# Attention with a linear kernel on one core: another order of work in the first batch, at each batch boundary and at the end

### Which function is being tuned?

```python
xt = gn(x).reshape(b, c, -1).transpose(0, 2, 1)          # (16, 6400, 256)
q, k, v = split(xt @ qkv_w.T + qkv_b)
k = relu(k + pos_enc); q = relu(q)                       # per head: 6400 x 32
z = 1.0 / (einsum('bic,bc->bi', q, k.sum(axis=1)) + 1e-06)
kv = einsum('bjc,bjd->bcd', k, v)
out = einsum('bic,bcd,bi->bid', q, kv, z)
y = x + (out @ proj_w.T + proj_b)                        # back to (16, 256, 80, 80)
```

### Which lines change?

In the first batch, ScalarE's step has another order (`first_step`), and the addition of the key bias to the position block goes from VectorE (`key_add`) to GpSimd (`pos_add`). The first square root of the normalisation goes ahead of the weights' copy. At the end of each batch but the last, normalising the next batch's first block goes ahead of `key_high`. In the last batch's last step and in `finish`, the queries left over, the key sums and the denominators go ahead of the outputs left over; z is loaded into five places (`z_places`) instead of two, so up to nine blocks ahead of the output; the scaled q has seven places (`u_last_of`) instead of three; two pairs of PSUM banks hold its copies instead of one. The diff, cut:

```diff
+        banks8 = ps("banks8", [P, 8, BLK])
+        psG = banks8[:, 0:2, :]
+        psX = banks8[:, 2:5, :]
+        psT = banks8[:, 5, :]
+        psK = banks8[:, 6:8, :]
+        pairs = (psK, banks8[:, 4:6, :])
...
+        mhl_last = hl_tail[:]
+        u_last_of = [hl[:, 2], hl[:, 3], xt[:].rearrange("p a b i n -> p (a b i n)").rearrange("p (a c n) -> p a c n", a=2, c=CC),
+                     kk[:].rearrange("p a i b n -> p (a i b n)").rearrange("p (a c n) -> p a c n", a=2, c=CC),
+                     hl[:, 0], hl[:, 1], uhl[:]]
+        z_places = [xn[:, 0], xn[:, 1], kt[:], zb[:, 0], zb[:, 1]]
...
+            def load_z_last(t):
+                if t == 0:
+                    sp.wait_ge(t_done, half_no(B - 1, 2 * LAST))
+                    sp.wait_ge(xl_ready, half_no(B - 1, 2 * LAST))
+                elif t == 2:
+                    sp.wait_ge(ks_done, NHB * B)
+                elif t == 3:
+                    sp.wait_ge(u_ready, blk_no(B - 2, LAST))
+                elif t >= 5:
+                    sp.wait_ge(u_ready, blk_no(B - 1, t - 5))
+                sp.wait_ge(z_stored[t // 8], 16 * B)
+                for h in range(HPC):
+                    sp.dma_start(z_places[t % 5][32 * h:32 * h + 32, :, 0:size(t)], z_rows(t)[h].partition_broadcast(HD)).then_inc(
+                        z_last[t % 5], 16)
...
+            store_z(B - 1, 0)
+            for t in range(5):
+                load_z_last(t)
+            store_y(B - 2, LAST - 3)
+            load_last(4)
             store_y(B - 2, LAST - 2)
-            load_last(4)
-            store_z(B - 1, 0)
-            load_zb(B - 1, 0)
-            load_zb(B - 1, 1)
+            store_z(B - 1, 1)
+            load_z_last(5)
             store_y(B - 2, LAST - 1)
             load_last(5)
+            load_z_last(6)
             store_y(B - 2, LAST)
+            load_z_last(7)
             load_last(6)
+            load_z_last(8)
             for t in range(NBLK):
-                if t + 2 == 8:
-                    store_z(B - 1, 1)
-                if t + 2 < NBLK:
-                    load_zb(B - 1, t + 2)
                 store_last(t)
+                if t + 9 < NBLK:
+                    load_z_last(t + 9)
                 if 7 <= t + 5 < LAST:
                     load_last(t + 5)
...
+                if (n, t) == (B - 1, LAST):
+                    return
...
-                u = [hl[:, 1], hl[:, 2], uhl]
-                query_a(n, 0)
+                q2, q1, q0 = LAST - 2, LAST - 1, LAST
+                def free(s, v):
+                    return lambda: pe.wait_ge(s, v)
+                def out_left(t, u, free0, free1):
+                    output(n - 2, t, u, psX[:, 0:2], lambda m: (free0, free1)[m]())
+                pe.wait_ge(q_saved, two_no(n - 1, q2 - 1, 0))
+                query(n - 1, q2, 0, 2)
                 gram(n - 1, NHB - 1)
+                pe.wait_ge(q_saved, two_no(n - 1, q2 - 1, 1))
+                query(n - 1, q2, 1, 0)
                 key_sums(n - 1, psT)
-                out_step(n, 0, uhl)
-                denominators(n - 1, 0, psK[:, 0])
-                query_b(n, 0)
+                pe.wait_ge(q_saved, two_no(n - 1, q2, 0))
+                query(n - 1, q1, 0, 2)
+                pe.wait_ge(kr_ready, NHB * n)
+                denominators(n - 1, 0, psK[:, 0, :])
+                query_to(n - 1, q1, 1, psK[:, 1, :])
+                pe.wait_ge(q_saved, two_no(n - 1, q1, 0))
+                for m in range(CC):
+                    query_to(n - 1, q0, m, psX[:, 2, m * HALF:(m + 1) * HALF])
+                out_left(q2 - 1, uhl, free(q_saved, two_no(n - 1, q2, 1)), free(out_ready, two_no(n - 2, q2 - 2, 1)))
                 kv_product(n - 1, psT)
-                query_a(n, 1)
-                out_step(n, 1, uhl)
+                denominators(n - 1, 1, psK[:, 1, :])
+                out_left(q2, hl[:, 0], free(out_ready, two_no(n - 2, q2 - 1, 0)), free(out_ready, two_no(n - 2, q2 - 1, 1)))
                 m_product(n - 1, psT)
-                query_b(n, 1)
-                denominators(n - 1, 1, psK[:, 1])
-                def tail_free(m):
-                    if m == 0:
-                        pe.wait_ge(q_saved, two_no(n - 1, LAST, 1))
-                output(n - 2, LAST, uhl, psX[:, 0:2], tail_free)
+                out_left(q1, hl[:, 1], free(out_ready, two_no(n - 2, q2, 0)), free(out_ready, two_no(n - 2, q2, 1)))
+                out_left(q0, uhl, free(out_ready, two_no(n - 2, q1, 0)), lambda: None)
...
             def key_add(n, h):
                 s = pos_slot(n, h)
-                dve.wait_ge(pos_landed[s], pos_no(n, h))
                 if first(n):
-                    both = posb[:, s, :].rearrange("p (i n) -> p i n", i=TILES)
-                    v.tensor_tensor(both, both, bk_b[:], ALU.add).then_inc(pos_added, 1)
                     dve.wait_ge(pos_added, h + 1)
+                else:
+                    dve.wait_ge(pos_landed[s], pos_no(n, h))
                 dve.wait_ge(k_done, half_no(n, h))
                 v.tensor_tensor(psK[:, par(n, h), :], psK[:, par(n, h), :], posb[:, s, :], ALU.add).then_inc(kt_ready, 1)
...
+            def first_step(t):
+                x_high_t(0, 2 * t)
+                key_high(0, 2 * t)
+                normalise(0, t + 1)
+                x_high_t(0, 2 * t + 1)
+                key_keep(0, 2 * t)
+                xn_high(0, t + 1)
+                if has_q(0, t):
+                    save_q(*q_at(0, t), 0, 2)
+                key_high(0, 2 * t + 1)
+                key_keep(0, 2 * t + 1)
+                if has_q(0, t):
+                    save_q(*q_at(0, t), 1, 0)
+                if t == 10:
+                    gn_root(1)
             def step(n, t):
+                if first(n) and t < LAST:
+                    first_step(t)
+                    return
                 if t in (1, 3) and not first(n):
                     z_plus(n - 1, t // 2, psX[:, 2])
                 x_high_t(n, 2 * t)
                 if t == 0 and not first(n):
                     g_copy(n - 1)
+                if t == LAST and n + 1 < B:
+                    normalise(n + 1, 0)
+                    xn_high(n + 1, 0)
                 key_high(n, 2 * t)
                 if has_q(n, t):
                     save_q(*q_at(n, t), 0, 2)
                 key_keep(n, 2 * t)
-                nxt = (n, t + 1) if t < LAST else (n + 1, 0)
-                if nxt[0] < B:
-                    normalise(*nxt)
-                    xn_high(*nxt)
+                if (n, t) == (B - 1, LAST):
+                    return
+                if t < LAST:
+                    normalise(n, t + 1)
+                    xn_high(n, t + 1)
...
                 g_copy(n - 1)
-                u_step(n, 0)
-                z_plus(n - 1, 0, psK[:, 0])
-                save_q(*q_at(n, 0), 1, 0)
-                save_q(*q_at(n, 1), 0, 2)
-                u_step(n, 1)
-                save_q(*q_at(n, 1), 1, 0)
-                m_high(n - 1)
-                z_plus(n - 1, 1, psK[:, 1])
+                save_q(n - 1, q2, 1, 0)
+                save_q(n - 1, q1, 0, 2)
+                z_plus(n - 1, 0, psK[:, 0, :])
+                save_from(n - 1, q1, 1, psK[:, 1, :])
+                act.wait_ge(q_done, two_no(n - 1, q0, 1))
+                for m in range(CC):
+                    save_from(n - 1, q0, m, psX[:, 2, m * HALF:(m + 1) * HALF])
+                u_left(q2, hl[:, 0], q_done, two_no(n - 1, 8, 1))
+                u_left(q1, hl[:, 1], q_done, two_no(n - 1, 9, 1))
+                z_plus(n - 1, 1, psK[:, 1, :])
+                u_left(q0, uhl, o_done, two_no(n - 2, q2 - 1, 1))
+                m_high_last()
...
+            gn_root(0)
             act.wait_ge(w_loaded, 16 * 5)
             a(wqk[:, 0, :, :], wqk_raw, ACT.Copy).then_inc(w_high, 1)
-            gn_root(0)
...
+            def pos_add(h):
+                s = pos_slot(0, h)
+                both = posb[:, s, :].rearrange("p (i n) -> p i n", i=TILES)
+                pool.wait_ge(pos_landed[s], pos_no(0, h))
+                g.tensor_tensor(both, both, bk_b[:], ALU.add).then_inc(pos_added, 1)
+            def scale_last(t):
+                pool.wait_ge(z_last[t % 5], 16 * HPC * (t // 5 + 1))
+                g.tensor_tensor(q_of(B - 1, t), q_of(B - 1, t), z_places[t % 5][:, :, 0:size(t)], ALU.mult).then_inc(u_ready, 1)
...
+                if first(n) and t < LAST:
+                    pos_add(2 * t + 2)
+                    xn_low(0, t + 1)
+                    key_sum(0, 2 * t)
+                    if t < LAST - 1:
+                        pos_add(2 * t + 3)
+                    key_sum(0, 2 * t + 1)
+                    return
```

More of the change, by code:

```diff
@@ L105, in build @@
         y_last = [sem(f"y_last{i}") for i in range(8)]
+        z_last = [sem(f"z_last{i}") for i in range(5)]
         x_first = [sem(f"x_first{i}") for i in range(4)]
@@ L211, in q_of @@
         def q_of(n, t):
+            if (n, t) == (B - 1, LAST - 1):
+                return posb[:, 0:CC]
```

(130 more changed lines are left out.)

### Where does the old version spend its time?

One profiled execution on the slowest core, in us unless ns is written; L12 is line 12 of the kernel. 1 busy time (PEld: TensorE's weight loads), 2 busy tenths in 40 slices (PEclk: granted clock), 3 DMA queues, 4 the chain that ended last, 5 costly groups with the idle time before them and its releaser, 6 DMA issues.

```text
span 2770.5 us, 45261 instructions
## 1 busy us (share of the span) xinstructions
PE 2625.4 (95%) x15812; PEld 2230.1 (80%) x15812; DVE 1610.3 (58%) x2525; ACT 1664.1 (60%) x2544; POOL 1929.7 (70%) x1192
## 2 busy tenths in 40 slices
PE   4779999999999999999999999999999999999985
PEld 3667878888887888878888887888888788888864
DVE  5555656656565566656666565565656566655443
ACT  3556656566565656666666665656656566665632
POOL 2436868687676877868687776867768686876842
PEclk9999999999999999999999999999999999999997
DMA  6446878788787887878788787868868787876756
GB/s 223 141 127 196 271 221 259 227 255 252 226 260 222 267 251 225 262 218 263 228 259 262 228 258 225 267 219 259 259 215 263 227 252 234 257 218 202 220 166 183
DMA packets 357471, 642.07 MB, mean 232 GB/s; under 512 B 34432, under 2 KB 55808, under 8 KB 357248
## 3 DMA queue, kind: packets, MB, share of 16 engines
q1 hardware_dynamic: 357248, 639.18, 74.3%
HBM read 519.25 MB, written 119.80 MB: 231 GB/s over the span
## 4 chain that ended last, share of the span: by engine, by line
PE 72%; DVE 10%; ACT 6%; issue 6%; POOL 3%; DMA 2%; SPq 1%; ACTq 0%; DVEq 0%; POOLq 0%
PE psK L514 17%; PE psX L536 15%; PE psX L567 15%; PE psG L526 10%; PE psG L528 5%; PE psT L505 5%; PE psX L553 3%; ACT xn L961 3%; DVE stats L767 2%; DVE psK L784 2%; DVE kk L789 2%; ACT xt L978 1%; POOL hl L1102 1%; POOL q L1120 1%; DVE zt L839 1%
## 5 line engine op out<-in xcount | busy, mean ns | idle before, releaser
L1116 POOL TENSOR_TENSOR kacc<-kacc,kt 128x512 f32<-128x512 f32 x368 | 478.4, 1300 | 380.5 <-ACT kt L990 378.0
L514 PE MATMUL psK<-wqk,hl 128*128 128x256 f32 x4608 | 651.3, 291 | 16.9 <-POOL hl L1102 16.9
L1102 POOL TENSOR_TENSOR hl<-xn,hl 128x512 fp32r<-128x512 f32 x384 | 497.6, 1318 | 243.2 <-ACT hl L973 243.2
L773 DVE TENSOR_TENSOR xt<-psT,xt 128x512 fp32r<-128x512 f32 x400 | 274.7, 687 | 626.9 <-ACT xt L978 626.8
L526 PE MATMUL psG<-kk,xt 128*128 128x512 f32 x1600 | 588.4, 401 | 21.4 <-DVE kk L789 21.4
L536 PE MATMUL psX<-hl,wqk 128*128 128x512 f32 x2304 | 600.4, 396 | 2.2 <-DVE xr L803 2.2
L514 PEld LDWEIGHTS psK<-wqk,hl 128*128 128x128 f32 x4608 | 580.5, 192 | 22.5 <-POOL hl L1102 22.5
L1120 POOL TENSOR_TENSOR q<-q,zb 128x1024 f32<-128x1024 f32 x192 | 461.5, 2404 | 158.3 <-DMA zb<-z_rows 158.3
L567 PE MATMUL psX<-uhl,mhl 128*128 128x512 f32 (+1 forms) x2364 | 557.7, 385 | 11.7 <-DVE uhl L899 11.7
L983 ACT ACTIVATE kk<-psK 128x512 fp32r<-128x512 f32 x400 | 239.8, 600 | 465.3 <-DVE psK L784 459.9
L567 PEld LDWEIGHTS psX<-uhl,mhl 128*128 128x128 f32 x2364 | 435.2, 189 | 103.0 <-DVE uhl L899 12.5
(11 more groups left out here) (112 smaller groups left out, 2354.8 us busy)
## 6 DMA issues: line engine op xcount, KB each, us to landing
zb<-z_rows SPq DMA_DIRECT2D x768, 128.0 KB, 4.4
posb<-pos_plus_bk SPq DMA_DIRECT2D x375, 256.0 KB, 5.4
xs<-in_x SPq DMA_DIRECT2D x184, 512.0 KB, 5.9
xa<-in_x SPq DMA_DIRECT2D x184, 512.0 KB, 6.0
xr<-in_x SPq DMA_DIRECT2D x184, 512.0 KB, 3.9
y<-xr SPq DMA_DIRECT2D x184, 512.0 KB, 6.7
z_rows<-zt SPq DMA_DIRECT2D x32, 256.0 KB, 5.4
posb<-in_pos SPq DMA_DIRECT2D x25, 256.0 KB, 2.8
```

What stands on the lines that cost most here:

```text
L514: last = mm(psK[:, par(n, h), i * C:(i + 1) * C], hl_of(t)[:, a, c, s:s + P], wqk[:, w, c, C:2 * C], start=(j == 0), stop=(j == len(terms) ...
L1102: g.tensor_tensor(hl_of(t)[:, 1, :, s], xn_of(n, t)[:, :, s], hl_of(t)[:, 0, :, s], ALU.subtract).then_inc(xl_ready, 1)
L1116: g.tensor_tensor(both, both, kt[:, par(n, h), :], ALU.add).then_inc(ks_done, 1)
```

### How long did it take before?

| what | value |
|---|---|
| time, median of 3 (lowest to highest) | 2763.82 us (2762.53 to 2765.61) |
| the profiled execution's own time / its span | 2772.32 us / 2770.5 us |
| TensorE matmul (PE) busy | 2625.4 us (95%) |
| VectorE (DVE), ScalarE (ACT), GpSimd (POOL) busy | 58%, 60%, 70% |
| data moved | 642.07 MB, mean 232 GB/s |
| chain that ended last, by engine | PE 72%, DVE 10%, ACT 6%, issue 6%, POOL 3%, DMA 2% |

### Did it help?

Faster: a run takes 3.4% less time than it did.

The kernel became faster, and by more than was forecast: 2667.88 us (median of 4, 2664.9 to 2672.08) against 2763.18 us, a ratio of 0.9656 (95% interval 0.9639 to 0.9673), 95.3 us less. The profiled execution of the changed kernel took 2664.9 us, with a span of 2663.1 us; the span before was 2770.5 us, from an execution some 9 us above the median.

A forecast was written before the change was run, and what follows sets the result against it. TensorE was taken as the limit over most of the run, a ScalarE-VectorE loop in the first batch, and waits for z, then transfers, at the end. 2764 - 23 (first batch) - 37 (end) = 2704 us, range 2682 to 2730.

The forecast's parts named there:

- The end: Last 13 output blocks: with z loaded ahead, transfers become the limit, about 19 MB in about 62 us; 37 us saved.
- The place and mechanism of the first batch: First batch: a ScalarE-VectorE loop, not TensorE, holds a 12.9 us step; moving two additions and the normalisation off it helps.
- Its size: First batch: 2.8 us a step lost to the loop, 1.9 us counted as gained in each of 12 steps, 23 us.
- the floor: First batch: PE's own work, taken from its busy 31.43 of 40 us, is 10.1 us a step.
- The discount for ScalarE: First batch: ScalarE's own sequence becomes nearly as long as PE's, so 1.9 us a step counted instead of 2.8.
- What left the loop: First batch: two additions of 0.78 us and the normalisation of 1.52 us leave the ScalarE-VectorE loop, 3.1 us a step.
- The boundaries: Batch boundaries: the reordering gives little, as PE hardly waits there; no term in the sum.
- The feared case: Last key half of 15 batches: PE waits for ScalarE's 2.6 us, neither end gains, about 2803 us; chance of slower 0.02.

### Why was the prediction too cautious?

The main causes of the 95.3 us are two, and both were measured by putting them back. The first batch is worth 46.0 us: with ScalarE's old order and the addition of the key bias on VectorE put back, the kernel took 2713.85 us instead of 2667.88. The end is worth 33.6 us through z loaded further ahead: with z of the last batch again loaded two blocks ahead, and VectorE's residual again ahead of the next low part, it took 2701.49 us. The sum, taken as if they were independent, is 79.6 us.

The forecast was 2704 us, 60 us less than before: 23 us from the first batch, 37 us from the end, little from the batch boundaries. Point by point:

- **The place and mechanism of the first batch: right.** A loop between ScalarE and VectorE held a step of 12.9 us; the two parts taken off it were the ones named. With either put back alone the kernel lost 10.2 us (the addition) and 26.0 us (the order), with both 46.0 us.
- **Its size: half of what it was, and this term of the sum, 23 us where 46.0 were measured, is the step that failed.** The forecast took PE's own work in a step from its busy share, 31.43 of 40 us, as 10.1 us, and so a possible gain of 2.8 us a step; it then took off another third, to 1.9 us, for ScalarE's own sequence. The changed kernel's step lasts 9.4 us, 3.5 us less, and over 12 steps that is 42 us. Of the 1.6 us a step that the forecast lacked, 0.7 are the floor and 0.9 the discount. PE's 10.1 us were no floor: in the changed kernel PE runs without a pause from 80 to 120 us, and a step is 9.4 us. A matmul's record still runs when the next has started, which shows in the kernel before in this timeline of PE:

```profile
125.11 0.47 PE L526 MATMUL psG<-kk,xt 128*128 128x512 f32 x1 [0.79 <-DVE kk L789]
125.41 0.28 PE L528 MATMUL psG<-kk,xt 128*128 128x256 f32 x1
125.53 0.39 PE L526 MATMUL psG<-kk,xt 128*128 128x512 f32 x1
125.76 0.28 PE L528 MATMUL psG<-kk,xt 128*128 128x256 f32 x1
```

  The record at 125.53 us lasts 0.39 us, but the next matmul starts 0.23 us later. In a dense stream the overlap is counted once; ahead of a pause the last record's tail, about 0.16 us, counts as busy. PE's waits between 80 and 160 us sum to 17.6 us in 18 pauses, about three a step: an estimate of half a microsecond a step in tails, to which the slower first matmul after a pause (0.47 us at 125.11, 0.39 at 125.53) adds. Together that is about the 0.7 us; no run takes the two apart. The Trainium skill says of this, in "Perfetto Trace Analysis", section "Identifying the Most-Contended Engine", that matmul busy share is no good measure of how near TensorE is to its limit, and that the share of weight loads should be used, with that of the peak arithmetic. For the weight loads this case agrees: they were busy 26.46 of 40 us before, which is 8.5 us of a 12.9 us step, and at the share that the changed kernel then reached (35.56 of 40) a step would be 9.6 us, near the 9.4 that came.
- **The discount for ScalarE: wrong too.** The forecast held ScalarE's own sequence to be nearly as long as PE's. ScalarE was busy 21.67 of 40 us, 7.0 us of a 12.9 us step, and is busy 28.65 of 40 us in the changed kernel's first batch, with PE at 40.00: PE became the limit, not ScalarE. The chain of waits now runs over GpSimd, which is busy 31.84 of 40 us.
- **What left the loop: more than was counted.** The forecast counted two additions of 0.78 us and a normalisation of 1.52 us, 3.1 us. The second addition lasts 0.69 us in the chain of waits before. But behind the normalisation ScalarE also made the high part of x ahead of the next copy, at 107.93 us, for which VectorE waits; the new order moves it behind that copy:

```profile
105.36 1.51 ACT L961 ACTIVATE xn<-q,nbias,rstd 128x512 f32<-128x512 f32 x2
106.96 1.06 ACT L973 ACTIVATE hl<-xn 128x1024 fp32r<-128x1024 f32 x1
```

  From 105.36 to 107.93 us it is 2.6 us, so about 4.0 us could leave the loop with the additions, more than the 3.5 that PE's 9.4 us allow. With 3.1 us alone the step could not have come down to 9.4.
- **The end: right in mechanism, near in size.** From the last copy of a batch's sums to the end of the span it is 36.7 us less, for the 37 forecast. Loads of z further ahead gave it, as argued; with them and VectorE's order back, 34.3 of those 36.7 us are lost again. The transfers did become the limit: 334 GB/s at a share of 1.01 in the 45 us of the last 13 blocks. The forecast had 19 MB in 62 us at 309 GB/s from the landing of z to the end. In the changed kernel, from GpSimd's first scaling of the last batch at 2604.63 us to the end of the span, 314 GB/s over 58.5 us are 18.4 MB, so count, rate and time were all near. Before, the same stretch ran from 2673.88 to 2770.5 us, 96.6 us, so it is 38.1 us shorter.
- **The order of VectorE belongs to the loads.** The forecast did not mention it. With z two blocks ahead and the new order the kernel took 2769.65 us, 101.8 us more, so more was lost than the whole change had won: the residual of a block waits for z two blocks on, whose load stands behind the store of the block before. The order can stand only with the loads far ahead.
- **The boundaries: little, but not settled.** The feared case, PE waiting 2.6 us at 15 boundaries, did not come: between 220 and 2560 us all of PE's waits in the changed kernel sum to 14.5 us. With the old order at the boundaries put back the kernel took 2676.03 us, 8.2 us more, with overlapping intervals; PE's waits for the two parts of x fall from 19.9 to 7.8 us with the new order there, while its waits for residuals grow by 4.7 us. Kernels with the same program up to the last batch's end differ by up to 13.7 us between the first and the last batch, so 8 us cannot be read from the medians.
- **What is left**: 95.3 - 79.6 = 15.7 us for the boundaries (about 8, unsettled), the earlier first square root (the first transposes start at 28.91 instead of 30.89 us), and the last batch's chain of denominators ahead of the outputs; the last two were not tried alone. The forecast put all of this at little or nothing; with 46.0 us in place of its 23 it would have come to 2681 us, and what is missing to 2667.88 lies here.

### What carries over to other kernels?

Take TensorE's floor in a stage that waits from the distance between the starts of its matmuls where it runs dense, or from its weight loads: the busy share of a stage with pauses gave 10.1 us here, the dense stage 9.4, and the gain counted against the first was too small. When one resource is loaded further ahead, look for the program order that was chosen with it: here the lookahead and VectorE's order were worth 33.6 us together, and the lookahead put back alone cost 101.8. And two parts of one change that lie on the same loop are tested together as well as alone: 10.2 and 26.0 us made 46.0.

### What did the hardware show that was not expected?

The 16 DMA engines moved 334 GB/s over 45 us at a share of 1.01, where the steady stretch shown ahead of the prediction gave 247 GB/s at 0.80. And the granted clock at the end was lower the more PE paused. In the 84 us of the last 13 blocks before, where PE paused ahead of nearly every block, for up to 8.6 us, it was 0.77 on average, between the full 2.4 GHz and half of it, with a block's 12 matmuls at up to 5.49 us; in the 45 us after it was 0.92, with such a group at 2.88 us where it ran at the full clock. In the kernel with z two blocks ahead and VectorE's new order, with 13.7 us from block to block, it was 0.65. How much of the gain at the end is the clock's was not measured; in the chain of waits of the kernel before, PE's matmuls stand only in the first and the last of these blocks.
